# The down projection moved two units behind gate and up, four rotating PSUM tiles, and a transform table without the constant frequency's sine row

## The diff under test

In the tables the Nyquist frequency takes column and row 0 in place of column and row NF = 256; the table `nyq_fix`, the tile `nyq`, the matmuls with one row and the one-row operations of VectorE and ScalarE fall away, and the scaling of `den` moves from VectorE to ScalarE. With the constant frequency gone, every correlation of a row is lower by the same amount.

In the feed-forward stage the down projection of unit n is issued during unit n + 2, three matmuls behind each pair of groups, and sums over the units in four PSUM tiles, one per token tile; `inner` becomes a ring of three units. The groups rotate through four PSUM tiles in place of six, in another order. ScalarE evicts three groups of a unit and VectorE five (four and four before); the three last groups of up are added in place by VectorE. GpSimd does one sum per unit in place of two, and one of the two products comes to it from VectorE. The last chunk's turning uses two of the group tiles. The four down tiles of a chunk are drained by ScalarE one after another.

```diff
@@ -60,11 +60,11 @@
     cos, sin = np.cos(ang), np.sin(ang)
     nyq = (-1.0) ** n
     fwd = np.concatenate([cos, sin], 1)
-    fwd[:, NF] = nyq
+    fwd[:, 0] = nyq
     fwd = fwd / np.sqrt(D) * 2.0 ** SH_F
     weight = np.where(f == 0, 1.0, 2.0)
     inv = np.concatenate([(cos * weight).T, (sin * weight).T], 0)
-    inv[NF] = nyq
...
         fwd, inv = (g.room[:, k * 2048:(k + 1) * 2048].bitcast(F16).rearrange("p (a k n) -> p a k n", a=2, k=KT)
                     for k in range(2))
...
@@ -165,7 +162,6 @@
             st.y = st.sq
             st.ys = sb(f"ys{u}", [P, 2, KT, QC], F16)
             st.pw = st.ys[:, :, 0:2, :]
...
@@ -348,18 +343,15 @@
                     turn(other(v).low16, sl.xs1, (sl.ln2_hi, sl.ln2_lo), [cl + 1] * QT, sl.t2)
                 if front:
                     if is_turn(n, 1):
-                        pe.wait_ge(s_inv, 32)
+                        pe.wait_ge(s_inv, 16)
                     pe.wait_ge(st.pw_hi, cf + 1)
                     pe.wait_ge(st.pw_lo, cf + 1)
                     for t in range(QT):
                         rows = slice(t * P, (t + 1) * P)
                         for m, (a, b) in enumerate(PASSES):
                             for k in range(2):
-                                pe.matmul(st.low[:, t, :], st.pw[:, a, k, rows], inv[:, b, k, :],
-                                          start=(m == 0 and k == 0), stop=False)
-                        for a in range(2):
-                            mm = pe.matmul(st.low[:, t, :], st.nyq[0:1, a, rows], nyq_fix[0:1, :],
-                                           start=False, stop=(a == 1))
+                                mm = pe.matmul(st.low[:, t, :], st.pw[:, a, k, rows], inv[:, b, k, :],
+                                               start=(m == 0 and k == 0), stop=(m == 2 and k == 1))
                         mm.then_inc(st.correlated, 1)
...
@@ -409,8 +401,6 @@
                                        scale=2.0 ** -(SH_X + SH_F))
                         act.activation(st.sq[:, f, :], st.high[:, f, :], ACT.Square,
                                        scale=2.0 ** -(SH_X + SH_F)).then_inc(st.squared, 1)
...
@@ -447,7 +437,7 @@
                     for t in range(1, QT):
                         correlations_out(t)
                     for t in range(QT):
-                        act.wait_ge(st.topped, QT * cf + t + 1)
...
                     for t in range(QT):
                         act.activation(st.top_exp[:, t, :], st.top[:, t, 2:8], ACT.Exp, bias=st.neg_top[:, t:t + 1],
                                        accum_out=st.den[:, t:t + 1]).then_inc(st.exped, 1)
+                    act.wait_ge(st.exped, 2 * QT * (cf + 1))
+                    act.activation(st.den[:, :], st.den[:, :], ACT.Copy,
+                                   scale=2.0 ** (SH_Y + SH_G)).then_inc(st.inverted, 1)
                     act.wait_ge(st.scaled, cf + 1)
...
@@ -543,22 +536,16 @@
                     dve.tensor_tensor(sw.bc, sw.spec[:, 2:4, :], sw.high[:, 0:2, :], ALU.mult)
                 if front:
                     dve.wait_ge(st.pw_hi, cf + 1)
-                    dve.scalar_tensor_tensor(st.nyq[0:1, 1, :], st.sq[0:1, 2, :], 2.0 ** SH_POW, st.nyq[0:1, 0, :],
-                                             ALU.mult, ALU.subtract)
                     dve.scalar_tensor_tensor(st.pw[:, 1, :, :], st.power, 2.0 ** SH_POW, st.pw[:, 0, :, :],
                                              ALU.mult, ALU.subtract).then_inc(st.pw_lo, 1)
                 if back:
                     dve.wait_ge(sw.dftw, BK * cb + 2)
                     dve.tensor_tensor(sw.bd, sw.spec[:, 2:4, :], sw.high[:, 2:4, :], ALU.mult).then_inc(sw.parts, 1)
                     dve.tensor_tensor(sw.ad, sw.spec[:, 0:2, :], sw.high[:, 2:4, :], ALU.mult).then_inc(sw.parts, 1)
-                    dve.wait_ge(sw.parts, 4 * cb + 1)
-                    dve.tensor_tensor(sw.y[:, 0:2, :], sw.ac, sw.bd, ALU.add).then_inc(sw.parts, 1)
-                    dve.wait_ge(sw.parts, 4 * cb + 3)
-                    dve.tensor_copy(sw.y[0:1, 0, :], sw.ac[0:1, 0, :]).then_inc(sw.mixed, 1)
-                    dve.tensor_tensor(sw.y[:, 2:4, :], sw.bc, sw.ad, ALU.subtract).then_inc(sw.parts, 1)
-                    dve.wait_ge(sw.parts, 4 * cb + 4)
-                    dve.tensor_copy(sw.y[0:1, 2, :], sw.bd[0:1, 0, :]).then_inc(sw.mixed, 1)
+                    dve.wait_ge(sw.parts, 2 * cb + 1)
+                    dve.tensor_tensor(sw.y[:, 0:2, :], sw.ac, sw.bd, ALU.add).then_inc(sw.mixed, 1)
+                    dve.wait_ge(sw.parts, 2 * cb + 2)
+                    dve.tensor_tensor(sw.y[:, 2:4, :], sw.bc, sw.ad, ALU.subtract).then_inc(sw.mixed, 1)
                     y_lo(sw, cb, 0)
...
@@ -582,7 +569,7 @@
                     for t in range(1, QT):
                         top(t)
...
@@ -611,9 +598,6 @@
                         add_mixed(t)
                 if front:
-                    dve.wait_ge(st.exped, 2 * QT * (cf + 1))
-                    dve.tensor_scalar(st.den[:, :], st.den[:, :], 2.0 ** (SH_Y + SH_G), None,
-                                      ALU.mult).then_inc(st.inverted, 1)
@@ -1332,8 +1316,10 @@
     nc, d = g.nc, g.dram
     GROUPS = 2 * KT
-    BANKS = 6
+    BANKS = 4
+    ORDER = (0, 1, 2, 4, 3, 5, 6, 7)
     UNITS = NCH * NT
+    RING = 3
...
-        inner = sb("inner", [P, 2, 2, NT, CH], F16)
+        inner = sb("inner", [P, RING, 2, CH], F16)
         wd = sb("wd_split", [P, NT, 2, D], F16)
-        part = sb("part", [P, 2, 4, CH])
+        part = sb("part", [P, 2, 3, CH])
         inn = sb("inn", [P, 2, CH])
-        half = sb("half", [P, 2, D], F16)
...
         group_ps = ctx.enter_context(nc.psum_tensor("group_ps", [P, BANKS, CH], F32))
-        down_ps = ctx.enter_context(nc.psum_tensor("down_ps", [P, 2, D], F32))
-        norm_banks = [down_ps[:, b, :].bitcast(F16).rearrange("p (k n) -> p k n", k=2) for b in range(2)]
+        down_ps = ctx.enter_context(nc.psum_tensor("down_ps", [P, TT, D], F32))
+        norm_banks = [group_ps[:, b, :].bitcast(F16).rearrange("p (k n) -> p k n", k=2) for b in range(2)]
...
-        ACT_GROUPS, DVE_GROUPS = {0: 0, 1: 1, 4: 2, 5: 3}, {2: 0, 3: 1, 6: 2, 7: 3}
+        ACT_GROUPS, DVE_GROUPS = (0, 1, 4), (2, 3, 5, 6, 7)
+        HOME = {0: 0, 2: 0, 1: 1, 3: 1, 4: 2, 5: 2, 6: 2, 7: 2}
+        TURNS = (NT - 2, NT - 1)
         def held(n, b):
-            return part[:, n % 2, 2 * (b // KT) + b % 2, :]
+            return part[:, n % 2, HOME[b], :]
+        def group_tile(b):
+            return group_ps[:, ORDER.index(b) % BANKS, :]
+        def group_done(n, b):
+            return GROUPS * n + ORDER.index(b) + 1
         def scale(n, b):
             return g.gu_scale[:, n % NT, b:b + 1]
-        def tile_out_after(n):
-            c, j = divmod(n, NT)
-            t = {3: 0, 6: 1, 9: 2}.get(j)
-            if c > 0 and t is not None:
-                return TT * (c - 1) + t
-            return TT * (c - 1) - 1 if c > 1 and j == 0 else None
+        def added_in(n):
+            c, j = divmod(n - 2, NT)
+            return TT * (c - 1) + j if c > 0 and j < TT else None
...
         def _(pe):
-            def groups(n):
+            def group(n, at):
+                b, back = ORDER[at], at - BANKS
+                m, old = (n, ORDER[back]) if back >= 0 else (n - 1, ORDER[back + GROUPS])
+                if m >= 0 and old in ACT_GROUPS:
+                    pe.wait_ge(s_act_out, 3 * m + ACT_GROUPS.index(old) + 1)
+                elif m >= 0:
+                    pe.wait_ge(s_dve_out, 5 * m + DVE_GROUPS.index(old) + 1)
+                j, c = n % NT, n // NT
+                for a in range(2):
+                    mm = pe.matmul(group_ps[:, at % BANKS, :], g.gu_int[:, j, b, :],
+                                   xT[:, a, b % KT, c * CH:(c + 1) * CH], start=(a == 0), stop=(a == 1))
+                mm.then_inc(s_group, 1)
+            def down(n, t):
                 c, j = divmod(n, NT)
+                if t == 0:
+                    pe.wait_ge(s_inn_lo, n + 1)
+                    if c == 0:
+                        pe.wait_ge(s_wd, 16 * NT)
+                if j == 0 and c > 0:
+                    pe.wait_ge(s_half, TT * (c - 1) + t + 1)
+                for m, (a, b) in enumerate(PASSES):
+                    mm = pe.matmul(down_ps[:, t, :], inner[:, n % RING, a, t * P:(t + 1) * P], wd[:, j, b, :],
+                                   start=(j == 0 and m == 0), stop=(j == NT - 1 and m == len(PASSES) - 1))
+                if t == TT - 1 or j == NT - 1:
+                    mm.then_inc(s_down, 1)
             for n in range(UNITS):
-                groups(n)
-                c, j = divmod(n, NT)
-                if n in (NT - 2, NT - 1):
-                    norm.turn(pe, n - (NT - 2))
-                if n == NT:
-                    pe.wait_ge(s_wd, 16 * NT)
-                if c > 0:
-                    down(c - 1, 12 * j, 12 * (j + 1))
-            down(NCH - 1, 0, 3 * NT * TT)
```

(164 more changed lines are left out.)

27 lines of the change are left out of this document (3 added, 24 removed).

## The computation

```python
# 1 mixing, per token row of D = 512
f = rfft(xh); corr = irfft(f * conj(f), n=L)
weights, delay = top_k(corr, int(log(L)))          # 6 of 512
x = x + sum over k of softmax(weights)[k] * roll(xh, -delay[k])
# 2 cross attention, 32 heads of 128: Wq, Wk, Wv, Wo, position bias, mask
x = x + ctx @ Wo
# 3 feed-forward, 4-bit weights dequantised per group of 128 rows, INTER = 1376
gate, up = x2 @ Wg, x2 @ Wu
inter = gate * sigmoid(gate) * up
x = x + (inter @ Wd)
```

## The kernel as it stood

| | us |
|---|---|
| median of 3 runs | 2078.5 (2076.13 to 2080.65) |
| the profiled execution's own time | 2077.09 |
| its span | 2075.3 |
| PE busy | 1984.9 (96%) |
| DVE busy | 1439.5 (69%) |
| ACT busy | 818.7 (39%) |
| POOL busy | 376.0 (18%) |

### One profiled run, no edit

One profiled execution on the slowest core, in us unless ns is written; L12 is line 12 of the kernel. 1 busy time (PEld: TensorE's weight loads), 2 busy tenths in 40 slices (PEclk: granted clock), 3 DMA queues, 4 the chain that ended last, 5 costly groups with the idle time before them and its releaser, 6 DMA issues. The chain is left out here.

```text
span 2075.3 us, 39996 instructions
## 1 busy us (share of the span) xinstructions
PE 1984.9 (96%) x17296; PEld 1134.3 (55%) x17296; DVE 1439.5 (69%) x2518; ACT 818.7 (39%) x1289; POOL 376.0 (18%) x253
## 2 busy tenths in 40 slices
PE   6888799999999999999999999999999998689999
PEld 4566456555655556555655555555655565234443
DVE  5999756666666665766666666655565568899995
ACT  3566423333333333233333333333333333565652
POOL 2333110000000000000000000000000001466663
PEclk8999999999999999999999999999999999999999
DMA  4000210212112111212112121211101000100000
GB/s 152 21 21 11 64 56 11 60 28 82 52 36 65 28 60 28 60 34 76 52 41 60 28 60 28 60 34 40 52 17 52 11 12 1 56 6 16 13 19 31
DMA packets 118802, 84.81 MB, mean 41 GB/s; under 512 B 75106, under 2 KB 102499, under 8 KB 118371
## 3 DMA queue, kind: packets, MB, share of 16 engines
q1 hardware_dynamic: 118626, 82.25, 13.7%
HBM read 75.16 MB, written 7.08 MB: 40 GB/s over the span
## 5 line engine op out<-in xcount | busy, mean ns | idle before, releaser
L95 PE MATMUL out_ps<-wo_split,headsT 128*128 128x512 f16 x1536 | 350.6, 380 | 1.0 <-DVE x L1081 1.0
L95 PE MATMUL proj_ps<-xT,wq_split 128*128 128x512 f16 x1536 | 343.3, 380 | 4.3 <-DVE wq_split L1025 3.8
L95 PE MATMUL proj_ps<-wv_split,cT 128*128 128x256 f16 x3072 | 346.5, 273 | 0.0
L95 PE MATMUL proj_ps<-cT,wk_split 128*128 128x512 f16 x1536 | 343.7, 380 | 2.7 <-DVE qT L1033 2.5
L95 PEld LDWEIGHTS proj_ps<-wv_split,cT 128*128 128x128 f16 x3072 | 295.3, 98 | 36.6
L799 POOL TENSOR_TENSOR bias<-bias,mask 128x512 f32<-128x512 f32 x64 | 85.3, 1334 | 1064.6 <-DMA bias<-in_fside_Bx32xSxS 1064.6
L95 PEld LDWEIGHTS proj_ps<-xT,wq_split 128*128 128x128 f16 x1536 | 150.6, 98 | 186.4 <-DVE wq_split L1025 4.3
L1033 DVE SCALAR_TENSOR_TENSOR kT<-proj_ps,kT 128x512 f16<-128x512 f32 x128 | 88.6, 692 | 223.0 <-ACT kT L941 223.0
L95 PEld LDWEIGHTS proj_ps<-cT,wk_split 128*128 128x128 f16 x1536 | 147.9, 98 | 170.8 <-issue 5.3
L95 PEld LDWEIGHTS out_ps<-wo_split,headsT 128*128 128x128 f16 x1536 | 139.8, 98 | 183.1 <-DVE x L1081 43.4
L1033 DVE SCALAR_TENSOR_TENSOR v<-proj_ps,v 128x512 f16<-128x512 f32 x128 | 88.6, 692 | 166.7 <-ACT v L941 166.7
(11 more groups left out here) (159 smaller groups left out, 2418.5 us busy)
## 6 DMA issues: line engine op xcount, KB each, us to landing
bias<-in_fside_Bx32xSxS SPq DMA_DIRECT2D x64, 256.0 KB, 3.9
room<-in_L_xattn_Wq SPq DMA_DIRECT2D x16, 512.0 KB, 3.8
room<-in_L_xattn_Wk SPq DMA_DIRECT2D x16, 512.0 KB, 4.9
room<-in_L_xattn_Wv SPq DMA_DIRECT2D x16, 512.0 KB, 6.6
room<-in_L_xattn_Wo SPq DMA_DIRECT2D x16, 512.0 KB, 7.5
gu_raw<-in_gu_q SPq DMA_DIRECT2D x11, 512.0 KB, 4.7
out<-x SPq DMA_DIRECT2D x16, 256.0 KB, 2.0
x<-in_x SPq DMA_DIRECT2D x1, 3072.0 KB, 16.6
```

What stands on the lines that cost most here:

```text
L95: mm = eng.matmul(out, lhs(a, k), rhs(b, k), start=(first and n == 0 and m == 0), stop=(last and n == end and m == len(PASSES) - 1))
```

## Forecast, written ahead of the run

It took VectorE to set the mixing stage's pace, with TensorE the next limit, and TensorE to be full in attention and, with both matmul kinds running, in feed-forward. 2078.5 - 18 - 4 gave about 2056 us, range 2037 to 2073.

## Timing with the edit

The kernel now needs 1.3% less time.

The kernel after takes 2049.08 us (2047.87 to 2050.33, 4 runs) against 2077.32 us for the kernel before in the same comparison: ratio 0.9865, 95% interval 0.9845 to 0.9885, so 28 us less. The span of its profiled execution is 2046.8 us; that of before was 2075.3 us.

A forecast was written before the change was run, and what follows sets the result against it.

The forecast's parts named there:

- feed-forward stage's three terms: Feed-forward stage: 17 us less at the end, 7 us given back to the ring, 6 us at chunk borders; net 4 us.
- VectorE's small instructions in the mixing stage: Mixing stage: scaling and one-row product alone free 23.3 us of VectorE; 18 us counted, as TensorE is the next limit.
- The end of the kernel: Feed-forward end: 132 down matmuls, 29 us, stood alone; now two units' matmuls and a chain, 12 us: 17 us less.
- The chain from engine to engine in a unit: Feed-forward units: the new ring across engines takes 6.2 us a unit, 44 x 0.15 = 7 us given back.
- draining the down tiles at three chunk borders: Feed-forward chunk borders: ScalarE drains four down tiles in a row inside the ring, some 2 us each, 6 us in all.
- The rival of 7.0 us in every unit: Feed-forward ring: POOL stays slow, 42 us more than TensorE needs, gains eaten, about 2085 us; slower was given 0.05.
- now carry theirs: Feed-forward start: the first eleven units, without down work before, now carry their down matmuls; no separate cost was counted.

## Review

### Why the prediction was right

The forecast was 2056 us with a range of 2037 to 2073 us; 2049.08 us was measured. The direction and the main cause, less work for VectorE in the mixing stage, were right. Of the feed-forward stage's three terms two were mis-sized and one was put at nothing without a reason; they nearly cancelled, and that is luck.

- **Main cause: VectorE's small instructions in the mixing stage.** The prediction said that VectorE sets the pace there and that taking small one-row and two-column work from it saves 18 us. The mixing change alone brought the kernel to 2056.0 us, and with the whole change attention's last eviction lies 21.8 us earlier. A half turn fell from 26.96 to 24.63 us, 2.33 us. Taken singly, moving the scaling of `den` to ScalarE gave 1.06 us, the two one-row copies 0.49 us, the one-row product with the ScalarE copy that feeds it 0.65 us, and the 32 one-row matmuls of TensorE 0.00 us. They add up to 2.20 of the 2.33. From the first add of mixed tokens into `x` to that of the eighth half turn, the time fell by 15.4 us (181.64 to 166.28 us). Another 5.1 us were won before that first add (64.0 to 58.9 us), and here the cause is open: with the one-row matmuls put back on tiles of zeros the first add came at 63.0 us, TensorE spent 17.1 us instead of 10.2 us of the first 52 us at 1.2 GHz, and the kernel took 2053.26 us, 4.2 us more. Whether the matmuls or the making ready of their tiles does this was not tested.
- **Why these instructions were dear.** The scaling of a 128 x 2 tile took 1.97 us in seven of eight half turns: in the one followed in the trace it started 0.18 us after a GpSimd operation of 2.13 us and ended 0.02 us behind it. In the first half turn, with no GpSimd operation beside it, it took 0.16 us, and on ScalarE 0.20 us. The Trainium skill, "SBUF — State Buffer", section "Who interferes with whom", says that VectorE in its two-port modes and GpSimd share a port pair, that the one which issues first holds it for its whole instruction while the other fully blocks, that a VectorE instruction with two inputs in SBUF contends with a GpSimd instruction that reads SBUF, and that ScalarE never waits on anyone. By that rule, the trace agrees: 1.97 against 0.16 us for the scaling. The prediction read the durations but did not ask whether the wait would pass on to the next instruction. For the one-row product it did in part: its own 1173 ns gave only 0.65 us, because the product behind it rose from 672 to 1108 ns. The prediction took 18 of the 23.3 us of scaling and one-row product because TensorE would be the next limit. It was not: with TensorE's matmuls back the half turn stayed at 24.64 us.
- **The end of the kernel.** The prediction said 17 us less once only two units' down matmuls stand behind the last unit: 29 us of matmuls before, 12 us of matmuls and a chain after (12.0 us measured behind the last unit). From the start of the last unit to the end took 39.8 us before and 18.0 us after, 21.8 us less. Right in kind, 5 us too small: it counted a chain at the new end and none at the old one, where TensorE was idle for 5.0 of the 39.8 us. With the mixing change alone the old end still took 39.8 us.
- **The chain from engine to engine in a unit.** The chain is GpSimd's sum, ScalarE's sigmoid, GpSimd's product, VectorE's product, ScalarE's high half and GpSimd's low half, and the next unit's sum stands behind that low half. The prediction said 7 us for a unit of 6.2 us where TensorE needs 6.05 us, and 6 us for draining the down tiles at three chunk borders, 13 us together. (28 x 50 / 230, its source for TensorE's time, is 6.09 us; the traces show 6.04 us.) The 6 us came out: behind each border stand one unit of 7.05 us and four of 6.31 us, which makes the 32 units behind the eleventh 6.2 us longer than 32 x 6.04 us. The 7 us did not: all others of the 32 take TensorE's 6.04 us. The prediction scaled down from GpSimd's 1521 ns and VectorE's 1550 ns, but with the two taking turns an undisturbed sum takes 1.27 us and VectorE's product 0.68 us, and the six steps add up to 5.6 us; where the chain catches up, from 1873.6 to 1897.1 us, the sums follow each other every 5.9 us. It also counted from an ideal: the same 32 units took 4.1 us more than 32 x 6.04 us before, so the change cost 2.1 us here. The rival of 7.0 us in every unit, 2085 us, fell with this.
- **The first eleven units: the step that failed.** The prediction put their price at nothing beside the 0.15 us a unit for the chain ("now carry theirs", of the down matmuls), and they became 13.1 us longer, 83.9 us against 70.8. Before, VectorE was busy for 64.31 of the 70.8 us and TensorE idle for 21.3 us. (The prediction read TensorE's share from 1800 to 1850 us, which takes in 12 us behind the eleventh unit.) After, TensorE carries 28 matmuls a unit from the third unit on. The last norm, which runs among these units, now stops it: 3.15 us while VectorE does the norm's small steps and the PSUM tiles stay full, and 3.72 us before the turning, behind a VectorE product that had waited out a GpSimd operation of 4.06 us. With the stops comes the lower clock, 0.92 granted on average. Without that norm the eleven units took 64.5 us at a clock of 1.00, and the kernel 2032.09 us, 17.0 us less. Of the 19.4 us between 83.9 and 64.5, 10.6 us are idle time of TensorE and 8.8 us busy time, from the clock and the turning's own matmuls (2.9 us); some 2 us are in the third unit, which waits for weights and not for the norm.

By terms: predicted 18 + 17 - 13 + 0 = 22 us, measured in the traces 21.8 + 21.8 - 2.1 - 13.1 = 28.4 us.

### What to carry to other kernels

When a tiny instruction shows a mean of 1 to 2 us, look up what GpSimd does at that moment. Here the time was a wait: moving the instruction to ScalarE removed it, while deleting another one handed part of the wait to the next in line. Test a suspected limit by putting the work back where it was, and look at the steady part and at the start apart: here 10.5 us of matmuls cost nothing per half turn, yet the kernel with them took 4.2 us more, and 0.56 us of copies cost 0.49 us in each half turn. Filling an idle engine in one stretch can make it the limit there, so whatever stops it in that stretch, such as a norm woven in, has to be priced anew.

### What was not expected of the hardware

- A VectorE product of 0.68 us took 3.98 us in one unit; it began 0.62 us after a GpSimd operation of 4.06 us started and ended 0.54 us behind it. The same product was never above 0.69 us in the kernel without that operation.
- A 128 x 4 step of the norm took 1.26 us beside GpSimd's sum of 1.26 us; its like in the mixing stage took 0.17 us.
- GpSimd's sum took 1.27 us undisturbed and 1.72 us where it started inside a VectorE add of two SBUF tiles, and that add took 1.21 us in place of 0.69 us because GpSimd's operation before was still running. So the loss goes both ways.
- TensorE's granted clock fell from 2.4 to 1.2 GHz three times in the eleven units, around stops of 2.27, 3.15 and 3.72 us, 13.6 us in all. It stayed at 2.4 GHz through the same units in the run without the norm, where the longest stop was 1.8 us.
